# Projections from two scaled f16 parts in three products, router logits behind the out projection, and a folded threshold search, in one transformer block on one core

## The chip, the cores and the metric

One core of one Trainium2 chip runs the whole program. The metric is the device time of one execution in microseconds; the median of three executions of the kernel before is 4010.33 us.

## The reference

The block has 8 batches of 1024 rows of 256 numbers. Cut to what matters:

```python
mod = (silu(c) @ wmod).reshape(8, 6, 1, 256)
sa, ca, ga, sb, cb, gb = mod[:, 0], ..., mod[:, 5]
ga = sign(ga) * maximum(abs(ga), 0.25)          # gb likewise
h = layernorm(x) * (1 + ca) + sa
# 16 heads of 64: q, k, v = h @ w_qkv
attn = softmax(q @ k.T / 8) @ v                 # per batch and head, 1024 x 1024
x = x + ga * (concat(attn) @ w_o)
h = layernorm(x) * (1 + cb) + sb
scores = softmax(h @ router_w + router_b)       # 8192 rows, 8 experts
G, idx = top_k(scores.T, 512)                   # each expert takes its 512 best rows
h1 = relu(h[idx] @ w1 + b1)                     # 256 -> 1024
eo = h1 @ w2 + b2                               # 1024 -> 256
x = x + gb * scatter_add(eo * G, idx)
```

All inputs and outputs are f32.

## The kernel before

**Stages.** A prologue computes the modulation table and a bound on the values, normalises the first batch's rows, turns them with TensorE into h_t (feature by row) and makes the first head's q, k and values. Then comes one loop over g = 0 to 127, batch b = g // 16 and head t = g % 16; in the text the heads of a batch are counted 1 to 16, so that head 15 is t = 14 and head 16 is t = 15. After it a short tail finishes the last batch, and the second part (ffn_phase) routes the rows and computes the experts. The engines' programs are written out by hand; each engine takes its instructions strictly in the order written, and semaphores join them.

**One head.** For each of 8 tiles of 128 key rows, TensorE makes the scores in PSUM (scores_first, L1033, and scores_last, L1041, two products of 512 columns each; the tiles st_ps are used in turn), ScalarE takes the exp into prob (exp_tile, L614) and copies it to f16 as p_hi (phi_tile, L620), and GpSimd makes the f16 rest p_lo (L500). TensorE then multiplies p_hi and p_lo with the values (weighted, L1066 and L1075), VectorE adds the parts (collect, L747, L748), and GpSimd divides (L508). The q and k of a head are kept as a high part (fp32r) and a rest: ScalarE copies the high parts (high_q L580, high_k L584), VectorE subtracts (lows, L717 and L719), and SP doubles the high parts into the other 64 partitions by DMA.

**Softmax's maximum** comes one head ahead. max_tile (L1018) multiplies the high parts of the next head, 8 tiles of two halves, into the one tile max_ps; VectorE reduces each half (L734) before the half can be written again; negate (L738) follows the eighth, TensorE turns the negated maxima into a row (max_row, L1025, eight small products), ScalarE copies that row (crow, L588), and it enters the next head's scores_last through the rest of q. In ScalarE's order high_q(g + 2, 0), crow(g + 1) and high_k(g + 2, 0) stand behind the eighth exp and copy of a head, and high_q, high_k(g + 1, 1) behind the second.

**The small PSUM tile.** Everything else that TensorE produces goes through one bank, ms_ps, filled in a fixed order (number_fills): "P" the projection of one half of the rows to q and k (project, L996: f32, 128 weights of q and k together, two products of 512 columns), "V" values of four heads for two row tiles (values, L1004: f32, four products of 256 columns), "L" the turned normalised rows of the next batch (turn_norm, L958, with VectorE's modulate, L711), "T" turned heads, "O" the out projection of a row tile (project_out, L987, added by VectorE, L754 or L756), "H" turned rows for the router, and "G" the router's logits (router_logits, L972: sixteen products of 8 columns, with add_bias, L796). A fill waits until the one before it was read. A head has "P" for (g + 1, second half) behind the first weighted sum and "P" for (g + 2, first half) between the eighth max tile and the row product; heads 2 to 13 have one "V", heads 16 and 1 two; head 15 has four "L"; the router's logits stand in heads 12 and 16, from the second batch on, ahead of the sixth max tile and of the out projection.

**GpSimd and SP.** Beside p_lo and the division GpSimd normalises the next batch's rows in heads 6 and 7, the routed rows in heads 8, 9, 12 and 13, and scales w_o in heads 9 and 14. SP issues all loads, in a fixed order for each head; load_wqk brings q and k weights of one head in two DMAs of 64 KB.

**The prologue's order.** SP loads wqk of head 1, the rows (xin), wqk of head 2, then all value weights (1 MB, wv_sb). GpSimd squares the value weights (L461), TensorE sums them (L1082), VectorE finds the bound (L830 to L837), GpSimd takes the power (L542), VectorE makes it a power of two (L841 to L848) and scales wv_sb (L853).

**The second part.** The search (L1487 to L1499) finds each expert's 512th score bit by bit, 30 rounds in a hardware loop: VectorE compares all scores of all experts with the candidates (L1488), TensorE counts over the partitions with four products (L1628), and VectorE adds (L1491), tests (L1493), shifts the bit (L1495) and sets threshold and candidate (L1496, L1498). Meanwhile ScalarE copies the first expert's weights to fp32r and GpSimd makes their rests (L1401). Behind the search VectorE makes two masks (L1502, L1503), TensorE ranks, and VectorE goes on from L1508.

## Time and profile before

| | |
|---|---|
| median of 3 executions | 4010.33 us (4006.7 to 4014.28) |
| the profiled execution | 4011.71 us, span 4010.0 us |
| TensorE products | 3716.0 us busy (93%) |
| TensorE weight loads | 2734.9 us (68%) |
| VectorE | 2375.4 us (59%) |
| ScalarE | 2786.9 us (70%) |
| GpSimd | 2825.6 us (70%) |
| granted TensorE clock, mean | 0.971 of full speed |

Busy times are shares of one profiled execution. TensorE's products are pipelined, so that a product's record overlaps the next one's, and a busy TensorE is not one at its peak. In a row of the timeline "x8" means that eight instructions of a group are merged into one row; the first number is the start, the second the length. "[... <-engine]" tells how long the engine was idle before it and whose instruction ended that.

### The profile page before, as it was taken

How to read it: one execution, taken by the hardware profiler on the slowest of the kernel's cores; microseconds unless marked ns; L12 is line 12 of the kernel's file. 1: busy time of each engine (PE TensorE's matmuls, PEld its weight loads, DVE VectorE, ACT ScalarE, POOL GpSimd, SP SyncE). 2: the span in 40 equal slices, each digit the busy share in tenths (PEclk: the TensorE clock that was granted, in tenths of full speed). 3: DMA queues.
4: the chain of work that ended last, by engine and by line, in shares of the span. 5: the costliest groups of instructions: out<-in, count | busy, mean ns of one | idle time of the engine just before them, and what ended most of it. 6: DMA issues, size and time to landing. Idle time of an engine off the chain costs nothing. (4 is left out here: it accounts for less than half of the span.)

```text
span 4010.0 us, 74395 instructions
## 1 busy us (share of the span) xinstructions
PE 3716.0 (93%) x29213; PEld 2734.9 (68%) x29214; DVE 2375.4 (59%) x4645; ACT 2786.9 (70%) x3155; POOL 2825.6 (70%) x2101
## 2 busy tenths in 40 slices
PE   5999999999999999999999999999999999971687
PEld 3667777777777777777777777777777777761566
DVE  5655665565665565565665565556655555645564
ACT  2878777777777777777777677777777777740354
POOL 2787668786788678776888678766887668840454
PEclk8999999999999999999999999999999999985899
DMA  2111111111111111111111111111111111121243
GB/s 53 43 28 38 30 43 33 47 33 47 29 30 48 33 40 33 44 37 46 29 46 38 35 33 38 38 38 42 30 48 39 29 33 46 29 61 22 60 123 79
DMA packets 192366, 167.16 MB, mean 42 GB/s; under 512 B 106768, under 2 KB 162072, under 8 KB 192032
## 3 DMA queue, kind: packets, MB, share of 16 engines
q1 hardware_dynamic: 184352, 149.86, 15.0%
q0 software_dynamic: 7680, 12.72, 1.6%
...
## 5 line engine op out<-in xcount | busy, mean ns | idle before, releaser
L500 POOL TENSOR_TENSOR p_lo<-prob,p_hi 128x1024 f16<-128x1024 f32 x1020 | 2170.9, 2138 | 853.9 <-ACT p_hi L620 853.5
L734 DVE TENSOR_REDUCE row_max<-max_ps 128x1 f32<-128x512 f32 x2048 | 1312.7, 683 | 321.6 <-PE max_ps L1018 307.7
L614 ACT ACTIVATE prob<-st_ps 128x1024 f32<-128x1024 f32 x1024 | 1042.2, 1018 | 580.3 <-PE st_ps L1041 577.1
L620 ACT ACTIVATE p_hi<-prob 128x1024 f16<-128x1024 f32 x1024 | 1082.7, 1057 | 88.8 <-ACT prob L614 1.9
L1018 PE MATMUL max_ps<-k_hl,q_hh 128*128 128x512 f32 x2048 | 798.8, 455 | 36.6 <-DVE row_max L734 20.1
L1033 PE MATMUL st_ps<-q_hh,k_hl 128*128 128x512 f32 x2048 | 703.9, 435 | 0.0
L1041 PE MATMUL st_ps<-q_lc,k_h 128*128 128x512 f32 x2048 | 628.7, 398 | 17.7 <-ACT q_lc L588 0.5
L1066 PE MATMUL pv_ps<-v_all,p_hi 128*128 128x129 f16 x8144 | 633.4, 221 | 2.5 <-ACT p_hi L620 2.3
L717 DVE TENSOR_TENSOR q_lc<-ms_ps,q_hh 64x512 fp32r<-64x512 f32 x256 | 174.6, 682 | 737.2 <-ACT k_hl L584 737.2
L1066 PEld LDWEIGHTS pv_ps<-v_all,p_hi 128*128 128x128 f16 x8144 | 474.7, 98 | 122.9 <-issue 102.5
L1018 PEld LDWEIGHTS max_ps<-k_hl,q_hh 128*128 128x128 f32 x2048 | 357.4, 190 | 237.7 <-DVE row_max L734 130.0
L996 PE MATMUL ms_ps<-h_t,wqk 128*128 128x512 f32 x1024 | 494.7, 606 | 6.0 <-DVE k_hl L719 3.5
L1041 PEld LDWEIGHTS st_ps<-q_lc,k_h 128*128 128x128 f32 x2048 | 374.9, 188 | 147.8 <-issue 69.8
L1033 PEld LDWEIGHTS st_ps<-q_hh,k_hl 128*128 128x128 f32 x2048 | 361.2, 189 | 120.8 <-issue 58.9
L1075 PE MATMUL pv_ps<-v_all,p_lo 128*128 128x65 f16 x8144 | 415.3, 193 | 5.6 <-POOL p_lo L500 5.1
L1075 PEld LDWEIGHTS pv_ps<-v_all,p_lo 128*128 128x128 f16 x8144 | 342.7, 97 | 7.2 <-POOL p_lo L500 7.2
L747 DVE TENSOR_REDUCE pv_sum<-pv_ps 128x128 f32<-128x256 f32 x509 | 215.2, 423 | 181.2 <-PE pv_ps L1075 177.0
L996 PEld LDWEIGHTS ms_ps<-h_t,wqk 128*128 128x128 f32 x1024 | 184.6, 190 | 139.5 <-issue 123.4
L1004 PE MATMUL ms_ps<-wv_sb,h_t 128*128 128x256 f32 x1024 | 244.3, 382 | 0.0
L987 PE MATMUL ms_ps<-wo_sb,heads_t 128*128 128x256 f32 x944 | 234.4, 393 | 6.9 <-ACT h_t L603 2.7
L1004 PEld LDWEIGHTS ms_ps<-wv_sb,h_t 128*128 128x128 f32 x1024 | 196.0, 191 | 30.9
L508 POOL TENSOR_TENSOR heads<-pv_sum,pv_inv 128x128 f32<-128x128 f32 x512 | 206.7, 404 | 10.2 <-DVE pv_inv L748 10.2
...
## 6 DMA issues: line engine op xcount, KB each, us to landing
q_hh<-q_hh SPq DMA_DIRECT2D x256, 128.0 KB, 2.2
k_h<-k_hl SPq DMA_DIRECT2D x128, 256.0 KB, 2.9
wqk<-in_L_attn_w_qkv_dram SPq DMA_DIRECT2D x256, 64.0 KB, 2.2
...
```

Source lines behind the costliest of these rows:

```text
L500: nc.gpsimd.tensor_tensor(p_lo[:, n % RP, :], prob[:, n % RB, :], p_hi[:, n % RP, :], ALU.subtract).then_inc(plo_ok, 1)
L614: nc.scalar.activation(prob[:, n % RB, :], st_ps[n % 2][:], ACT.Exp, scale=SCALE).then_inc(exp_ok, 1)
L620: nc.scalar.activation(p_hi[:, n % RP, :], prob[:, n % RB, :], ACT.Copy).then_inc(phi_ok, 1)
L734: nc.vector.tensor_reduce(row_max[:, i, h:h + 1], max_ps[:, half_cols(h)], AX.X, ALU.max).then_inc(max_red, 1)
L987: mm = nc.tensor.matmul(ms_ps[:, 0:D], heads_t[:, a * (NP // 2) + i, tile_cols(q)], wo_sb[:, a, i, :], start=(i == 0), stop=(i == NP // 2 ...
L996: mm = nc.tensor.matmul(ms_ps[:], wqk[g % 2][:, kt].rearrange("p a n -> p (a n)"), h_t[:, kt, half_cols(h)], start=(kt == 0), stop=(kt == ...
L1004: mm = nc.tensor.matmul(ms_ps[:, i * HG * N:(i + 1) * HG * N], h_t[:, kt, tile_cols(2 * f + i)], wv_sb[:, kt, (gi % 4) * HG:(gi % 4 + 1) * ...
L1018: mm = nc.tensor.matmul(max_ps[:, half_cols(h)], q_hh[u][:, tile_cols(i)], k_hl[u][:, half_cols(h)], start=True, stop=True)
L1033: nc.tensor.matmul(st_ps[j % 2][:, half_cols(h)], k_hl[g % 2][:, tile_cols(j)], q_hh[g % 2][:, half_cols(h)], start=True, stop=False)
L1041: mm = nc.tensor.matmul(st_ps[j % 2][:, half_cols(h)], k_h1[g % 2][:, tile_cols(j)], q_lc[g % 2][:, half_cols(h)], start=False, stop=True)
L1066: nc.tensor.matmul(o, p_hi[:, (n + kb) % RP, tile_cols(q)], v_all[gi % 2][:, kb, g % HG, 0:VHI], start=(kb == 0), stop=False)
L1075: mm = nc.tensor.matmul(o[:, 0:VLO], p_lo[:, (n + kb) % RP, tile_cols(q)], v_all[gi % 2][:, kb, g % HG, 0:VLO], start=False, stop=(kb == N ...
```

## The change

- **Projections and values.** Rows and weights of q, k and v are multiplied by powers of two and split into a high and a low f16 part; each product is the sum of three (high with high, low weights with high rows, high weights with low rows). Thus "P" has six products of 512 columns and "V" twelve of 256.
- **Rows.** modulate scales and writes back into ms_ps, ScalarE copies the high part (norm_high), VectorE subtracts for the low part (norm_low), and only then is the bank free. In ScalarE's order of head 15 the four copies stand behind the fourth, fifth, sixth and seventh copy of probabilities.
- **Weights.** The prologue loads all weights of q, k and v first and the rows behind them, sums their squares (ScalarE), computes three scales, makes the f16 parts (ScalarE and VectorE), and SP stores those of q and k to DRAM, from where load_w16 brings 128 KB a head in one DMA.
- **Scales undone.** The exp takes its scale from a one-column tile (exp_scale), and so do the value copies (v_back).
- **Router logits** stand behind the seventh max tile, and so behind the out projection, and their addition behind the out projection's on VectorE.
- **Search.** The scores are turned so that each expert has 16 partitions of 512 scores (four turns, a copy, four DMAs); a round is one comparison with its sum (accum_out), one product of one column, a test, and two small steps; the 30 rounds are written out. The threshold is turned back behind it.
- **First expert's weight rests** go from GpSimd to VectorE, behind the masks.

```diff
-            def load_wqk(g):
-                u, t = g % 2, g % H
+            def load_w16(g):
+                u = g % 2
                 if g >= 2:
                     sp.wait_ge(ms_full, filled("P", g - 2, 1))
-                for a in range(2):
-                    sp.dma_start(wqk[u][:, :, a, :],
-                                 w_qkv[t, a].rearrange("(t p) n -> p t n", p=PART)).then_inc(wqk_ld[u], 16)
+                src = w16_all[:, g] if g < 2 else w16_dram[g % H].rearrange("p (s t m) -> p s t m", s=2, t=KT)
+                sp.dma_start(w16[u][:], src).then_inc(w16_ld[u], 16)
...
-            load_wqk(0)
+            for t in range(KT):
+                sp.dma_start(wv_raw[:, t], w_qkv[:, 2, t * PART:(t + 1) * PART, :].rearrange("h p n -> p h n")).then_inc(wv_ld, 16)
+                for a in range(2):
+                    sp.dma_start(wqk_raw[:, t, :, a, :], w_qkv[:, a, t * PART:(t + 1) * PART, :].rearrange("h p n -> p h n")).then_inc(wqk_ld, 16)
...
-            load_wqk(1)
-            for t in range(KT):
-                sp.dma_start(wv_sb[:, t], w_qkv[:, 2, t * PART:(t + 1) * PART, :].rearrange("h p n -> p h n")).then_inc(wv_ld, 16)
...
+            sp.wait_ge(w16_lo, 2)
+            load_w16(0)
+            load_w16(1)
+            sp.dma_start(w16_dram.rearrange("h p m -> p h m"), w16_all.rearrange("p h s t m -> p h (s t m)")).then_inc(w16_st, 16)
...
+            sp.wait_ge(w16_st, 16)
...
+                                     ms_ps[:].rearrange("p (k h n) -> p k h n", k=2, n=N), ACT.Copy,
+                                     scale=v_back[:, 0:1]).then_inc(vhi_ok, 1)
+
+            def norm_high(b, i):
+                kt, h = i % 2, i // 2
+                act.wait_ge(h_mod_ok, b * (2 * KT) + i + 1)
+                nc.scalar.activation(h_hi[:, kt, half_cols(h)], ms_ps[:], ACT.Copy).then_inc(hhi_ok, 1)
...
-                nc.scalar.activation(prob[:, n % RB, :], st_ps[n % 2][:], ACT.Exp, scale=SCALE).then_inc(exp_ok, 1)
+                nc.scalar.activation(prob[:, n % RB, :], st_ps[n % 2][:], ACT.Exp, scale=exp_scale[:, 0:1]).then_inc(exp_ok, 1)
...
+            act.wait_ge(scale_ok, 3)
+            for kt in range(KT):
+                nc.scalar.activation(w16_all[:, :, 0, kt, :], wqk_raw[:, kt].rearrange("p h a n -> p h (a n)"), ACT.Copy,
+                                     scale=scales[:, 1:2]).then_inc(w16_ok, 1)
+            nc.scalar.activation(wv_hi[:], wv_raw, ACT.Copy, scale=scales[:, 1:2]).then_inc(wv_ok, 1)
...
-                nc.vector.tensor_scalar(h_t[:, kt, half_cols(h)], ms_ps[:], mod_t[:, KT + kt, b:b + 1], mod_t[:, kt, b:b + 1],
-                                        ALU.mult, ALU.add).then_inc(ms_free, 2)
+                nc.vector.tensor_scalar(ms_ps[:], ms_ps[:], mod_h[:, KT + kt, b:b + 1], mod_h[:, kt, b:b + 1],
+                                        ALU.mult, ALU.add).then_inc(h_mod_ok, 1)
+
+            def norm_low(b, i):
+                kt, h = i % 2, i // 2
+                dve.wait_ge(hhi_ok, b * (2 * KT) + i + 1)
+                nc.vector.tensor_tensor(h_lo[:, kt, half_cols(h)], ms_ps[:], h_hi[:, kt, half_cols(h)],
+                                        ALU.subtract).then_inc(ms_free, 2)
...
-                nc.vector.tensor_tensor(v_all[gi % 2][:, 2 * f:2 * f + 2, :, N + 1:2 * N + 1],
-                                        ms_ps[:].rearrange("p (k h n) -> p k h n", k=2, n=N),
-                                        v_all[gi % 2][:, 2 * f:2 * f + 2, :, 0:N], ALU.subtract).then_inc(ms_free, 2)
+                nc.vector.scalar_tensor_tensor(out=v_all[gi % 2][:, 2 * f:2 * f + 2, :, N + 1:2 * N + 1],
+                                               in0=ms_ps[:].rearrange("p (k h n) -> p k h n", k=2, n=N), scalar=v_back[:, 0:1],
+                                               in1=v_all[gi % 2][:, 2 * f:2 * f + 2, :, 0:N],
+                                               op0=ALU.mult, op1=ALU.subtract).then_inc(ms_free, 2)
...
+            step(nc.vector.tensor_scalar(scales[:], scales[:], SAFE, None, ALU.mult))
+            power_of_two(scales[:])
+            step(nc.vector.tensor_scalar(scales[:, 0:2], scales[:, 0:2], 2.0 ** -30, 2.0 ** 30, ALU.max, ALU.min))
...
+            nc.vector.tensor_tensor(v_back[:], both[:], scales[:, 2:3], ALU.mult).then_inc(scale_ok, 1)
+            nc.vector.scalar_tensor_tensor(out=exp_scale[:], in0=both[:], scalar=SCALE, in1=both[:],
+                                           op0=ALU.mult, op1=ALU.mult).then_inc(scale_ok, 1)
...
+            for kt in range(KT):
+                dve.wait_ge(w16_ok, kt + 1)
+                nc.vector.scalar_tensor_tensor(out=w16_all[:, :, 1, kt, :], in0=wqk_raw[:, kt].rearrange("p h a n -> p h (a n)"),
+                                               scalar=scales[:, 1:2], in1=w16_all[:, :, 0, kt, :],
+                                               op0=ALU.mult, op1=ALU.subtract).then_inc(w16_lo, 1)
...
-                if logits_of(g):
-                    add_bias(*logits_of(g))
+                    norm_low(next_norm(g), 3)
                 if more:
                     reduce_max(g + 1, 5)
                 if projected_out(g):
                     add_out(*projected_out(g))
+                if logits_of(g):
+                    add_bias(*logits_of(g))
...
             def project(g, h):
...
                 if h == 0:
-                    pe.wait_ge(wqk_ld[g % 2], 32 * (g // 2 + 1))
-                for kt in range(KT):
-                    mm = nc.tensor.matmul(ms_ps[:], wqk[g % 2][:, kt].rearrange("p a n -> p (a n)"), h_t[:, kt, half_cols(h)],
-                                          start=(kt == 0), stop=(kt == KT - 1))
+                    pe.wait_ge(w16_ld[g % 2], 16 * (g // 2 + 1))
+                for i, (part, rows) in enumerate(((0, h_hi), (1, h_hi), (0, h_lo))):
+                    for kt in range(KT):
+                        mm = nc.tensor.matmul(ms_ps[:], w16[g % 2][:, part, kt, :], rows[:, kt, half_cols(h)],
+                                              start=(i == 0 and kt == 0), stop=(i == 2 and kt == KT - 1))
                 mm.then_inc(ms_full, 1)
...
             def values(gi, f):
...
+                heads_of = slice((gi % 4) * HG, (gi % 4 + 1) * HG)
                 for i in range(2):
-                    for kt in range(KT):
-                        mm = nc.tensor.matmul(ms_ps[:, i * HG * N:(i + 1) * HG * N], h_t[:, kt, tile_cols(2 * f + i)],
-                                              wv_sb[:, kt, (gi % 4) * HG:(gi % 4 + 1) * HG, :].rearrange("p h n -> p (h n)"),
-                                              start=(kt == 0), stop=(kt == KT - 1))
+                    for j, (rows, w) in enumerate(((h_hi, wv_hi), (h_hi, wv_lo), (h_lo, wv_hi))):
+                        for kt in range(KT):
+                            mm = nc.tensor.matmul(ms_ps[:, i * HG * N:(i + 1) * HG * N], rows[:, kt, tile_cols(2 * f + i)],
+                                                  w[:, kt, heads_of, :].rearrange("p h n -> p (h n)"),
+                                                  start=(j == 0 and kt == 0), stop=(j == 2 and kt == KT - 1))
                 mm.then_inc(ms_full, 1)
...
-                if logits_of(g):
-                    router_logits(*logits_of(g))
                 if more:
                     max_tile(g + 1, 5)
                 if projected_out(g):
                     project_out(*projected_out(g))
                 if more:
                     max_tile(g + 1, 6)
+                if logits_of(g):
+                    router_logits(*logits_of(g))
                 if turned_late(g) is not None:
...
+            def load_groups(i):
+                rows_of = PART // GP // (E // 2) * GP
+                sp.dma_start(by_group[i * rows_of:(i + 1) * rows_of, :].rearrange("p (r n) -> p r n", n=PART),
+                             by_block[:, i, :]).then_inc(group_ld, 16)
+
+            sp.wait_ge(block_ok, 1)
+            for i in range(E // 2):
+                load_groups(i)
             for e in range(2):
...
+            act.wait_ge(block_mm, 1)
+            nc.scalar.activation(by_block[:], a_ps[0][:].rearrange("p (i n) -> p i n", n=PART), ACT.Copy).then_inc(block_ok, 1)
...
+            dve.wait_ge(group_ld, 16 * (E // 2))
+            for i in range(TOP_BIT + 1):
+                last = i == TOP_BIT
+                nc.vector.tensor_scalar(mask[:, 0].rearrange("p e n -> p (e n)"), by_group[:], cand[:].bitcast(F32), None,
+                                        ALU.is_ge, ALU.add, accum_out=cnt[:]).then_inc(cnt_in, 1)
+                if not last:
+                    nc.vector.tensor_scalar(trial[:], thr[:], 1 << (TOP_BIT - 1 - i), None, ALU.bitwise_or).then_inc(bs, 1)
                 dve.wait_ge(cnt_mm, i + 1)
-                nc.vector.tensor_reduce(cnt[:], c_ps[:, 0:E * CHUNK].rearrange("p (e n) -> p e n", n=CHUNK), AX.X, ALU.add).then_inc(bs, 1)
-                dve.wait_ge(bs, i * STEP_BS + 1)
-                nc.vector.tensor_scalar(flag[:], cnt[:], float(TK), None, ALU.is_ge).then_inc(bs, 1)
-                dve.wait_ge(bs, i * STEP_BS + 2)
-                nc.vector.tensor_scalar(bit[:], bit[:], 1, None, ALU.logical_shift_right).then_inc(bs, 1)
-                nc.vector.copy_predicated(thr[:], flag[:], cand[:]).then_inc(bs, 1)
-                dve.wait_ge(bs, i * STEP_BS + 4)
-                nc.vector.tensor_tensor(cand[:], thr[:], bit[:], ALU.bitwise_or).then_inc(bs, 1)
-                dve.wait_ge(bs, i * STEP_BS + 5)
-
-            thr_bc = thr[:].bitcast(F32).unsqueeze(2).to_broadcast([PART, E, NB])
+                nc.vector.tensor_scalar(flag[:], c_ps[:, 0:1], float(TK), float(1 << (TOP_BIT - i)), ALU.is_ge, ALU.mult).then_inc(bs, 1)
+                dve.wait_ge(bs, i * STEP_BS + (1 if last else 2))
+                if not last:
+                    nc.vector.tensor_tensor(cand[:], flag[:], trial[:], ALU.bitwise_or).then_inc(bs, 1)
+                nc.vector.tensor_tensor(thr[:], flag[:], thr[:], ALU.bitwise_or).then_inc(bs, 1)
+                dve.wait_ge(bs, i * STEP_BS + (2 if last else 4))
+            nc.vector.tensor_copy(by_group[:, 0:PART], thr[:].bitcast(F32).to_broadcast([PART, PART])).then_inc(bs, 1)
+            dve.wait_ge(thr_mm, 1)
+            nc.vector.tensor_copy(thr_all[:], c_ps[:, 0:PART].rearrange("p (e n) -> p e n", n=GP)[:, :, 0]).then_inc(bs, 1)
+            dve.wait_ge(bs, TOP_BIT * STEP_BS + 4)
+
+            thr_bc = thr_all[:].unsqueeze(2).to_broadcast([PART, E, NB])
             nc.vector.tensor_tensor(mask[:, 0], scores[:], thr_bc, ALU.is_gt).then_inc(mask_ok, 1)
             nc.vector.tensor_tensor(mask[:, 1], scores[:], thr_bc, ALU.is_equal).then_inc(mask_ok, 1)
 
+            for i, (raw, low, high) in enumerate(((w1_sb, w1_lo, w1_hi), (w2_sb, w2_lo, w2_hi))):
+                dve.wait_ge(w_hi_ok, i + 1)
+                nc.vector.tensor_tensor(low[0][:], raw[:], high[0][:].bitcast(F32), ALU.subtract).then_inc(w_lo_ok, 1)
...
+            pe.wait_ge(by_expert_ok, 1)
+            for i in range(E // 2):
+                mm = nc.tensor.transpose(a_ps[0][:, i * PART:(i + 1) * PART],
+                                         scores[:, 2 * i:2 * i + 2, :].rearrange("p e n -> p (e n)"), ident[:])
+            mm.then_inc(block_mm, 1)
+            pe.wait_ge(gsum, 3)
+            for i in range(TOP_BIT + 1):
                 pe.wait_ge(cnt_in, i + 1)
-
-                for n in range(0, NB, CHUNK):
-                    mm = nc.tensor.matmul(c_ps[:, 0:E * CHUNK], ones_bf[:], mask[:, 0, :, n:n + CHUNK],
-                                          start=(n == 0), stop=(n == NB - CHUNK))
-                mm.then_inc(cnt_mm, 1)
+                nc.tensor.matmul(c_ps[:, 0:1], group_sum[:].rearrange("p e n -> p (e n)"), cnt[:], start=True, stop=True).then_inc(cnt_mm, 1)
+            pe.wait_ge(bs, TOP_BIT * STEP_BS + 3)
+            nc.tensor.transpose(c_ps[:, 0:PART], by_group[:, 0:PART], ident[:]).then_inc(thr_mm, 1)
             pe.wait_ge(mask_ok, 2)
             for m in range(2):
                 src = mask[:, m].rearrange("p e n -> p (e n)")
```

## Rows read from the trace of the kernel before

**Rows 1.** Busy time per stretch: attention; engines' busy us, PEclk, DMA share, GB/s

```profile
80.00:3597.00 3517.00, 3429.74 (x27574) 2520.57 (x27572) 2095.04 (x4125) 2648.04 (x2968) 2659.79 (x1981) 0.99 0.15 37
```

**Rows 2.** Timeline of TensorE in one head

```profile
2053.78 0.61 PE L1025 MATMUL max_ps<-ident_bf,neg_max 128*1 128x128 bf16 x8
...
2058.07 1.96 PE L996 MATMUL ms_ps<-h_t,wqk 128*128 128x512 f32 x4
...
2060.80 0.63 PE L1066 MATMUL pv_ps<-v_all,p_hi 128*128 128x129 f16 x8
...
2062.74 0.63 PE L1041 MATMUL st_ps<-q_lc,k_h 128*128 128x512 f32 x2
2063.22 0.73 PE L1018 MATMUL max_ps<-k_hl,q_hh 128*128 128x512 f32 x2
```

**Rows 3.** Timeline of ScalarE and VectorE in the same head

```profile
2052.73 1.06 ACT L620 ACTIVATE p_hi<-prob 128x1024 f16<-128x1024 f32 x1
...
2054.50 1.01 ACT L588 ACTIVATE q_lc<-max_ps 1x1024 fp32r<-1x1024 f32 x1
...
2053.17 0.17 DVE L738 TENSOR_REDUCE neg_max<-row_max 128x8 bf16<-128x16 f32 x1
...
2062.47 0.69 DVE L719 TENSOR_TENSOR k_hl<-ms_ps,k_hl 64x512 fp32r<-64x512 f32 x1
```

**Rows 4.** Groups of weight loads by line: busy, mean ns, idle before, releasers

```profile
L1018 PEld LDWEIGHTS max_ps<-k_hl,q_hh 128*128 128x128 f32 x2048 | 357.4, 190 | 237.7 <-DVE row_max L734 130.0 <-issue 36.8 <-DVE k_hl L719 35.2
```

**Rows 5.** Waits of ScalarE: us in total, times, longest

```profile
ACT q_hh L580 <- PE ms_ps L996: 83.0, 63, 36.0
```

**Rows 6.** Timeline of the same batch: values on TensorE, ScalarE and VectorE

```profile
2067.09 1.89 PE L1004 MATMUL ms_ps<-wv_sb,h_t 128*128 128x256 f32 x8
...
2069.28 0.63 PE L1066 MATMUL pv_ps<-v_all,p_hi 128*128 128x129 f16 x8
...
2069.36 0.58 ACT L594 ACTIVATE v_all<-ms_ps 128x512 f16<-128x512 f32 x1
...
2070.44 0.69 DVE L727 TENSOR_TENSOR v_all<-ms_ps,v_all 128x512 f16<-128x512 f32 x1
```

**Rows 7.** Groups of ScalarE by line

```profile
L1438 ACT ACTIVATE hid<-a_ps,b_sb 128x512 f32<-128x512 f32 x64 | 44.1, 689 | 38.4 <-PE a_ps L1663 32.2 <-issue 4.0
...
L1445 ACT ACTIVATE y_t<-y_ps 128x512 f32<-128x512 f32 x16 | 9.6, 598 | 48.5 <-PE y_ps L1673 48.5
```

**Rows 8.** Timeline of heads 15 and 16 of a batch

```profile
2203.87 0.81 DVE L711 TENSOR_SCALAR h_t<-ms_ps,mod_t 128x512 f32<-128x512 f32 x1 [0.30 <-PE ms_ps L958]
...
2210.78 1.97 PE L987 MATMUL ms_ps<-wo_sb,heads_t 128*128 128x256 f32 x8 [0.31 <-DVE h_t L711]
...
2239.82 2.40 PE L972 MATMUL ms_ps<-rw_sb,h_t 128*128 128x8 f32 x16 [0.84 <-DVE v_all L727]
```

**Rows 9.** Busy time per stretch in head 16

```profile
2242.00:2246.00 4.00, 4.00 (x11) 3.24 (x11) 1.48 (x3) 0.00 (x0) 1.39 (x1) 0.50 0.01 2
```

**Rows 10.** Timeline of the prologue

```profile
15.04 2.71 DVE L700 BATCH_NORM_STATS2 stats<-xin 128x6 f32<-128x256 f32 x8 [3.73 <-DMA xin<-in_L_attn_inputs_dram]
...
19.84 3.60 POOL L461 TENSOR_TENSOR prob<-wv_sb 128x2048 f32<-128x2048 f32 x1 [17.89 <-DMA wv_sb<-in_L_attn_w_qkv_dram]
...
42.88 3.71 PE L996 MATMUL ms_ps<-h_t,wqk 128*128 128x512 f32 x4 [0.98 <-DVE h_t L711]
```

**Rows 11.** Timeline of the threshold search, its start and its end

```profile
3602.97 0.69 DVE L1488 TENSOR_TENSOR mask<-scores,cand 128x512 bf16<-128x512 f32 x1 [0.24 <-DVE cand L1484]
...
3607.13 8.95 POOL L1401 TENSOR_TENSOR w_lo<-w_sb,w_hi 128x2048 fp32r<-128x2048 f32 x2 [9.47 <-ACT w_hi L1423]
...
3611.70 4.42 DVE L1495 TENSOR_SCALAR bit<-bit 128x8 int32<-128x8 int32 x1
...
3699.75 0.69 DVE L1502 TENSOR_TENSOR mask<-scores,thr 128x512 bf16<-128x512 f32 x1 [0.31 <-DVE cand L1498]
...
3703.02 1.29 DVE L1508 COPY tot<-a_ps 128x512 f32<-128x512 f32 x2 [1.99 <-PE a_ps L1635]
```

163 lines of the change are left out of this document (117 added, 46 removed).

## The prediction

> **What bounds the kernel now.** I began with the busy time per stretch. Attention fills 80 to 3597 us, and there TensorE computes for 3430 of 3517 us [rows 1]: whatever shortens its work looks like gain. So I went on to the timeline of one head, ordered by engine, to see who starts whom. A head runs from one row product (L1025) to the next. In the head that begins at 2053.78 the first max tile (L1018) starts at 2063.22. TensorE's last product before it began at 2062.74 and takes about 0.47, so it was just free [rows 2]. But the other chain ends at the same moment. ScalarE copies the row (L588, 2054.50), then works through a k copy, exp, copy, exp, copy, and the q and k copies of the next head, each exp and each copy of probabilities about 1.05 (as L620), and VectorE's second subtraction (L719) ends at 2063.16 [rows 3]. The weight loads of L1018 stood idle 35.2 us for that subtraction, some 0.28 in each of 127 heads [rows 4]. The first 9.4 us of a head are thus set by ScalarE and VectorE as much as by TensorE; only what follows, up to the eighth score tile, is TensorE's alone. The search for the thresholds is a chain through VectorE and TensorE with nothing beside it.
>
> **The change part by part.**
> *Projections.* L996 starts at 2058.07 and L1066 at 2060.80; between them lie the projection and four one-pass products of 512 columns [rows 2]. Two such take 0.48 (L1041 to L1018) [rows 2], so four take 0.93 and the projection 1.80. Six f16 products at the same 0.233 take 1.40: 0.40 less on TensorE, 256 times. I take f16 to stream like the one-pass products, since eight f16 ones of 129 columns span 0.62 [rows 2]; the bounds are 1.3 and 1.5. But what of it counts? The half that stands ahead of the first max tile counts for nothing, since ScalarE and VectorE start that tile. The other half precedes the row product and the q copy. ScalarE's q copy waited for a projection in 63 of 256 cases, 83.0 us, of which 36.0 were the very first; one more was in the prologue [rows 5]: so in 61 heads, with 0.7 of wait each, it can gain, in the others the copy stands behind the eighth copy of probabilities anyway. The row product also needs the negated maximum, ready at 2053.34 against 2053.78 [rows 3], so at most 0.36; I take 0.3 x 61 = **-18 us** (bounds 0 and -94, all of it in every head).
> *exp with its scale from a tile.* A ScalarE instruction of 128x512 out of PSUM takes 598 ns as a plain copy (L1445) and 689 ns with a bias read from a tile (L1438) [rows 7]: 91 ns. Every exp gets such an operand. Two of them lie in the chain to the first max tile, where no idle time takes them up: 0.18 x 127 = **+23 us** (bounds 0, if the read hides in the wait, and +0.27 x 127 = +34, if the eighth exp counts too). By the Trainium skill, page ScalarE: Activation LUTs, section What ACT_TABLE_LOAD costs, each pointer operand adds about 93 ns; by that page the term would be 24, and the trace agrees for a bias.
> *Values.* L1004 at 2067.09 to L1066 at 2069.28 is 2.19; less two one-pass products it is 1.73. Twelve f16 products of 256 columns at 0.116 are 1.40: 0.33 less [rows 6]. This lies in the part that TensorE sets. But the low part follows the high copy, which ends at 2069.94, while the low part starts at 2070.44 [rows 6]: 0.5 of slack. The copy comes 0.18 later (the exp's pointer and its own), so VectorE starts 0.26 earlier, and its subtraction with a scalar costs 0.06 more. 0.22 x 128 = **-28 us** (bounds -42 and -10). GpSimd's normalising heads come nearer to their limit: **+5** (0 to 12).
> *Rows in two parts.* For 7 batches, in head 15, each of four turned tiles had one VectorE pass (L711, 0.81) before its PSUM bank was free [rows 8]. Now it needs that pass, a ScalarE copy (0.6) that stands behind a copy of probabilities, and a second VectorE pass (0.69, as L719), and VectorE is held meanwhile with its row maxima behind it. I carried head 15 (row product at 2189.85) through with these durations and the 1.05 of an exp or a copy. The second tile's pass began at 2203.87 and ended 2204.68, and that freed the bank [rows 8]. Now the first tile's low part ends at 2203.35 (its copy stands behind the fourth copy of probabilities), then come a sum of values and two row maxima, so the second tile's pass ends at 2205.9, its copy at 2206.55, its low part at 2207.3: 2.6 late. The third's ends at 2213.4, since its copy stands behind the sixth copy of probabilities, which itself waited for score tile 6, the fourth's at 2216.9. The out projection needs the fourth tile's bank, and it started at 2210.78 [rows 8]: 6.1 us later, 7 times, **+43 us** (25 to 60). What is late next are the max tiles, each for the reduction of the one before, as VectorE runs in order.
> *Router logits.* Behind the values they waited 0.84 us in head 16, and their 16 tiny products took 2.40 [rows 8] at a clock falling to half: 2242 to 2246 ran at 0.50, the 1.2 GHz level, with TensorE busy throughout [rows 9], so 2 us of work were lost there. Behind the out projection the wait for the values is gone, 0.84 in 6 batches (5 us), and with it, I take it, the drop; other batches show shorter ones, so 1.6 in 6 batches (10 us): **-15** (-17 to 0). In the order of VectorE the bias add now stands ahead of the seventh maximum, which holds the eighth max tile by 0.5; the exp and copy of the eighth score tile (2.1) cover that, as the q copy stands behind them. But the row parts leave TensorE idle for some 6 us of head 15, and the clock may fall there: 1.4 in 7 batches, **+10** (0 to 50).
> *Prologue.* 3 MB of weights now come ahead of the rows. The last megabyte of values took from 15.04, when the rows were there, to 19.84 [rows 10], 4.8 us, a rate of 0.21 MB per us; by it, and with larger pieces going faster, the rows land near 25 instead of 15. VectorE's statistics stand first in its order, so everything behind them moves, but 5.6 of the 10 are taken up by GpSimd, which squared the values (until 23.4) before it could turn the statistics round: the modulation table is 4.4 later. Then the scale steps (12 small ones, 2.5), which stood behind the turned rows, come ahead of them, ScalarE and VectorE split the weights (7), and each turned tile takes 3.5 instead of 2.1 (four: 6). The first projection moves from 42.88 [rows 10] to 62.4; f16 gives 2 back at half clock: **+18** (8 to 32). The SP queue's new 2 MB store stands ahead of the first q copies but has some 10 us until they are due. In each later head SP issues one load of 128 KB in place of two of 64 KB, one issue less ahead of the q and k copies: nothing, as these are waited for by no row that I found.
> *Search.* It runs from 3602.97 to 3699.75, 96.8 us for 30 rounds, and in that lie the two instructions that waited out GpSimd's weight parts (L1495 4.42, beside L1401 of 8.95) [rows 11]. The other 29 rounds are 3.0 each: comparison 0.69 (L1488), four products, a reduction, four small instructions and the loop's turn [rows 11]. A new round is a comparison with a sum (at most the 0.69, at best 0.43, and 0.1 to read the sum), 0.4 for a one-column product, two small instructions in series with their semaphores (0.5), and no loop: 1.45 to 1.7, in the middle 48 for 30. Before it stand four turns, a copy and four transfers (about 6), behind it the turn of the threshold (1). The weight parts on VectorE cost 4.6, of which the 2.0 between 3701.0 and 3703.02 were idle [rows 11]: 2.6. SP loads the second expert's weights only behind these parts, some 45 us later than now; they are needed after the first expert's hidden rows, and the search's end is followed by 50 us of ranking and gathering, so this costs nothing, and without that cover it would cost the load's 6 us. 96.8 - 48 - 7 - 2.6 gives **-39** (-30 to -50), the lower end if a one-column product costs no less than the four did.
> Together: -18 + 23 - 28 + 5 + 43 - 15 + 10 + 18 - 39 = -1. The profiled execution took 4011.71 us (span 4010.0), 1.4 above the median of 4010.33; and 4011.71 - 1 - 1.4 is 4009.3: I forecast 4009 for the median, own range 3985 to 4033 (the bounds above are independent, and few terms will lie at theirs). About 0.2% (8 us) is what a measurement of this kernel can tell from no change.
>
> **Rivals.**
> *TensorE sets the pace after all.* If the chain to the first max tile has slack that the rows do not show, all projections count: 0.37 x 255 = 94 instead of 18, 3933 us. For it speaks 3430 of 3517 us busy [rows 1]; against it the idle weight loads [rows 4] and the tie at 2063.2. Chance 0.10.
> *The scale operand costs nothing*, as ScalarE may read it while it waits for the scores: -23, and 12 more with the values, whose low part then starts earlier, 3974 us. The 91 ns were seen where the instruction had also waited [rows 7], which speaks against. Chance 0.13.
> *The clock falls in head 15 and stays.* The row parts leave TensorE idle in pieces of 1 to 2.5 us, and it fell in head 16 after less [rows 8, 9]. If it then stays low through half of head 16, some 14 us, TensorE loses 7 us in each of 7 batches: 49 against the 10 booked, 4048 us. It decides if the granted clock of head 16 starts at 0.5. Where TensorE waits for maxima the lower clock costs little, which speaks against. The Trainium skill, page TensorE: Matmul & The Clock Gate, section Why this matters for your kernels, also warns of idle gaps between bursts. Chance 0.20.
> *The search is not shorter*: if the sum takes its own long instruction or the rounds wait for code, the 39 go, 4048 us. Chance 0.05.
>
> **How the numbers follow.** The forecast has 0.52, of which 0.17 below 4002, 0.20 within 8 us of the median, 0.15 above 4018. Faster: 0.17 + 0.10 + 0.13 = 0.40; same 0.20; slower: 0.15 + 0.20 + 0.05 = 0.40. The range for 8 in 10 runs from 3955, short of the first rival, to 4060, past the third.
>
> **What would show it.** Right: projections of about 1.4 us and yet a longer wait of L1018's loads for the k part; exp near 1110 ns; normal heads shorter by 0.2 to 0.4 only, head 15 longer by some 6; head 16 near 30 at full clock; search of 50 us; a first projection near 63. Wrong: heads over 0.8 us shorter (first rival), exp still at 1018 ns (second), a clock of 0.5 through head 16 (third), rounds of over 2 us.

## The result and the profile after

The changed kernel takes 4023.17 us (median of 11 executions, 4018.46 to 4024.47) against 4009.21 for the kernel before beside it (11, 4006.5 to 4017.29): a ratio of 1.0032, 95% interval 1.0024 to 1.0041, so 10 to 16 us slower. The forecast was 4009, that is no change, to within the 8 us that it named as the limit of what can be told apart. The profiled execution took 4020.62 us with a span of 4018.9, 8.9 more than the span of before. All ratios below are to the kernel before on the same chip. The changed kernel itself was not timed beside the experiments on it, so I set their ratios against its 1.0032; each of the two intervals is some 3.5 us or more to either side, so that a difference from the changed kernel of 5 us or less is not clear of nothing by timing alone.

The stages in the two traces (each between two landmarks):

| stretch | before | after | difference |
|---|---|---|---|
| start to the first row product | 80.7 | 99.5 | +18.8 |
| first to last row product (127 heads) | 3451.1 | 3484.2 | +33.1 |
| last row product to the softmax of the scores | 65.2 | 64.0 | -1.3 |
| softmax to the counts of the ranking (L1508, L1642) | 105.9 | 62.5 | -43.4 |
| from there to the end | 307.0 | 308.6 | +1.7 |

The search gives 43, the prologue takes 19, and attention takes 33 where 20 was forecast. By kind of head, after less before, from the row products' starts: the 103 heads that are neither the first, nor 12, 15 or 16 of a batch: -24.0; the heads 12: +4.2; the heads 15: +58.2; the heads 16: -6.4; the first: +1.1.

**A plain head.** Busy time from the first row product to the softmax, then TensorE, ScalarE and VectorE in the head that answers to [rows 2, 3] (start, duration; in brackets the wait before it and what ended it):

```profile
99.50:3648.00 3548.50, 3320.71 (x28575) 2415.86 (x28574) 2134.26 (x4154) 2757.34 (x2996) 2666.99 (x1983) 0.99 0.14 37
```

```profile
2090.98 0.61 PE L1126 MATMUL max_ps<-ident_bf,neg_max 128*1 128x128 bf16 x8
...
2095.55 1.03 PE L1095 MATMUL ms_ps<-h_hi,w 128*128 128x512 f16 x4
...
2097.76 0.63 PE L1167 MATMUL pv_ps<-v_all,p_hi 128*128 128x129 f16 x8
...
2099.71 0.63 PE L1142 MATMUL st_ps<-q_lc,k_h 128*128 128x512 f32 x2
2100.89 0.73 PE L1119 MATMUL max_ps<-k_hl,q_hh 128*128 128x512 f32 x2 [0.55 <-DVE k_hl L785]
```

```profile
2091.98 1.01 ACT L625 ACTIVATE q_lc<-max_ps 1x1024 fp32r<-1x1024 f32 x1
...
2096.05 1.10 ACT L659 ACTIVATE prob<-st_ps,exp_scale 128x1024 f32<-128x1024 f32 x1
```

```profile
2090.76 0.17 DVE L805 TENSOR_REDUCE neg_max<-row_max 128x8 bf16<-128x16 f32 x1
...
2100.14 0.69 DVE L785 TENSOR_TENSOR k_hl<-ms_ps,k_hl 64x512 fp32r<-64x512 f32 x1
```

TensorE computes for 3321 us in place of 3430 [rows 1], 109 less, and the stretch is 32 longer. The head shows why: the fourth score tile's last product starts 8.73 after the row product (8.96 before), but the first max tile starts at 9.91 in place of 9.44 [rows 2] and now waits 0.55 for VectorE's low part of k. By the same lines a projection takes 1.28 (2095.55 to 2097.76, less 0.93 for the four other products), where the forecast had 1.40 and the kernel before 1.80. In all, the weight loads of that line wait for the low part of k 118.3 us (35.2 before [rows 4]), while ScalarE's q copy waits for projections 38 times and 31.0 us in place of 63 and 83.0, of which 36.0 were the very first [rows 5]:

```profile
PEld max_ps L1119 <- DVE k_hl L785: 118.3, 120, 2.8
```

```profile
ACT q_hh L617 <- PE ms_ps L1095: 31.0, 38, 4.3
```

```profile
L659 ACT ACTIVATE prob<-st_ps,exp_scale 128x1024 f32<-128x1024 f32 x1024 | 1135.7, 1109 | 490.3 <-PE st_ps L1142 478.4
```

exp takes 1109 ns, 91 more, which is the 91 between the two lines of [rows 7].

**Head 15** of a batch (it begins at 2228.34, as 2189.85 did before), low parts of the rows and out projection, and the busy time of a stretch of it (the column after the five engines is the granted clock):

```profile
2245.26 0.69 DVE L777 TENSOR_TENSOR h_lo<-ms_ps,h_hi 128x512 f16<-128x512 f32 x1 [0.73 <-ACT h_hi L638]
...
2251.52 0.69 DVE L777 TENSOR_TENSOR h_lo<-ms_ps,h_hi 128x512 f16<-128x512 f32 x1 [1.59 <-ACT h_hi L638]
...
2254.87 0.69 DVE L777 TENSOR_TENSOR h_lo<-ms_ps,h_hi 128x512 f16<-128x512 f32 x1 [0.73 <-ACT h_hi L638]
...
2255.71 3.75 PE L1085 MATMUL ms_ps<-wo_sb,heads_t 128*128 128x256 f32 x8 [1.75 <-DVE h_lo L777]
```

```profile
2256.00:2260.00 4.00, 4.00 (x10) 2.87 (x9) 0.85 (x3) 0.00 (x0) 0.00 (x0) 0.50 0.00 0
```

The out projection starts 27.37 after the row product in place of 20.93 [rows 8], 6.4 later (6.1 was booked). In the 6 us before it TensorE stood idle for 1.81 and 1.75, waiting for the low parts. It then runs at the 1.2 GHz level, 3.75 in place of 1.97, and from its start to the next row product it is 8.22 in place of 6.30: 1.9 more, where 1.4 was booked. With both, this head 15 is 8.4 longer.

**Head 16** of the same batch (it begins at 2263.93): out projection and logits, and the stretch behind them.

```profile
2286.40 1.97 PE L1085 MATMUL ms_ps<-wo_sb,heads_t 128*128 128x256 f32 x8 [0.44 <-DVE v_all L793]
...
2288.94 1.95 PE L1070 MATMUL ms_ps<-rw_sb,h_t 128*128 128x8 f32 x16
```

```profile
2292.00:2296.00 4.00, 4.00 (x18) 1.74 (x18) 1.84 (x4) 2.75 (x3) 1.36 (x1) 0.65 0.00 0
```

The logits wait for nothing now, and the clock still falls, between 2291 and 2292, less than 1.2 us behind them; in the same head of the kernel before it fell while they ran [rows 8, 9]. It falls in the heads 16 of five of the six batches 2 to 7, as in the first profile of the kernel before. In two batches it falls in head 12 too, where it fell in no trace that has the logits ahead of the out projection.

**Prologue and search.** VectorE's statistics of the rows, its low part of the weights and the first projection; then the first two rounds of the search, the weight parts and the first step behind them:

```profile
26.70 2.71 DVE L760 BATCH_NORM_STATS2 stats<-xin 128x6 f32<-128x256 f32 x8 [16.36 <-DMA xin<-in_L_attn_inputs_dram]
...
47.69 4.62 DVE L936 SCALAR_TENSOR_TENSOR heads_t<-heads_t,scales 128x2048 f16<-128x2048 f32 x2 [2.15 <-ACT heads_t L669]
...
64.88 1.89 PE L1095 MATMUL ms_ps<-h_hi,w 128*128 128x512 f16 x4 [2.34 <-DVE h_lo L777]
```

```profile
3658.69 0.75 DVE L1616 TENSOR_SCALAR_CACHE_REDUCE mask<-by_group,cand 128x512 bf16<-128x512 f32 x1 [5.34 <-DMA by_group<-by_block]
...
3660.25 0.75 DVE L1616 TENSOR_SCALAR_CACHE_REDUCE mask<-by_group,cand 128x512 bf16<-128x512 f32 x1
...
3705.86 4.49 DVE L1638 TENSOR_TENSOR w_lo<-w_sb,w_hi 128x2048 fp32r<-128x2048 f32 x2
3710.26 1.28 DVE L1642 COPY tot<-a_ps 128x512 f32<-128x512 f32 x2
```

The rows are there at 26.7 in place of 15.0 [rows 10], the first projection starts 22.0 later. A round takes 1.50 (all 30: 45.0, forecast 48).

### The profile page after: what moved, and what is told of

The parts are those of the page before. It is cut to its first block and busy times, and to the rows that moved or that the text cites. A ratio compares the mean times of both kernels' runs of the same rounds, so it can differ in the third digit from the quotient of the medians.

```text
span 4018.9 us, 75920 instructions
## 1 busy us (share of the span) xinstructions
PE 3598.4 (90%) x30155; PEld 2624.3 (65%) x30155; DVE 2408.3 (60%) x4691; ACT 2911.3 (72%) x3195; POOL 2825.2 (70%) x2102
## 5 line engine op out<-in xcount | busy, mean ns | idle before, releaser
L659 ACT ACTIVATE prob<-st_ps,exp_scale 128x1024 f32<-128x1024 f32 x1024 | 1135.7, 1109 | 490.3 <-PE st_ps L1142 478.4
L1134 PE MATMUL st_ps<-q_hh,k_hl 128*128 128x512 f32 x2048 | 677.0, 422 | 0.0
L1095 PE MATMUL ms_ps<-h_hi,w 128*128 128x512 f16 x1024 | 271.8, 389 | 7.5 <-DVE k_hl L785 3.5
L1085 PE MATMUL ms_ps<-wo_sb,heads_t 128*128 128x256 f32 x944 | 238.0, 397 | 21.8 <-DVE h_lo L777 11.7
L1085 PEld LDWEIGHTS ms_ps<-wo_sb,heads_t 128*128 128x128 f32 x944 | 183.5, 198 | 57.0 <-issue 32.1
L785 DVE TENSOR_TENSOR k_hl<-ms_ps,k_hl 64x512 fp32r<-64x512 f32 x256 | 177.9, 695 | 8.1
L617 ACT ACTIVATE q_hh<-ms_ps 64x512 fp32r<-64x512 f32 x256 | 148.1, 578 | 31.3 <-PE ms_ps L1095 31.0
```

The source lines that it names most:

```text
L659: nc.scalar.activation(prob[:, n % RB, :], st_ps[n % 2][:], ACT.Exp, scale=exp_scale[:, 0:1]).then_inc(exp_ok, 1)
L1085: mm = nc.tensor.matmul(ms_ps[:, 0:D], heads_t[:, a * (NP // 2) + i, tile_cols(q)], wo_sb[:, a, i, :], start=(i == 0), stop=(i == NP // 2 ...
L1095: mm = nc.tensor.matmul(ms_ps[:], w16[g % 2][:, part, kt, :], rows[:, kt, half_cols(h)], start=(i == 0 and kt == 0), stop=(i == 2 and kt = ...
L1134: nc.tensor.matmul(st_ps[j % 2][:, half_cols(h)], k_hl[g % 2][:, tile_cols(j)], q_hh[g % 2][:, half_cols(h)], start=True, stop=False)
```

## The experiments

My theory when I planned them: the change is a sum of terms that can be undone one by one, and the forecast missed by the size of one, the logits, and less by some others. The rivals stand in each expectation. Edits are against the changed kernel where nothing else is said; heads are counted from the traces as above.

**The search alone,** in the kernel before: its second half as changed.

> The kernel before with the folded search alone (and with it the weight parts of the first expert on VectorE). If the parts of the change add up as the two traces stand side by side, 43 us go between the softmax and the ranking and up to 2 come back in the experts: 3964 to 3969. The forecast's term was 39, so 3970. The rival, that the folded search only looks shorter because it starts later in the trace (its loads and code then already there, something that the longer run gave it), gives less: above 3975.

3966.8 us, ratio 0.9891 (0.9875 to 0.9907): 44 less. From the softmax to the counts of the ranking it takes 62.4 us, as in the changed kernel, and its heads are those of before. This is the fastest complete kernel of the case.

**The logits alone,** in the kernel before (the cut shows TensorE's order; the numbering of the fills and VectorE's order, with the bias add behind the out projection's, change with it):

```diff
-                if logits_of(g):
-                    router_logits(*logits_of(g))
                 if more:
                     max_tile(g + 1, 5)
                 if projected_out(g):
                     project_out(*projected_out(g))
                 if more:
                     max_tile(g + 1, 6)
+                if logits_of(g):
+                    router_logits(*logits_of(g))
```

> The kernel before with the router logits behind the out projection alone. The forecast had 15 us less (3994), as the fall of the clock in head 16 would go with the wait for the values. By the trace of the change the half clock comes back some 6 us later in the same head and there is one in head 12 in some batches: 0 to 4 less, 4005 to 4009, with a stretch of 0.5 in head 16 behind the logits. If the move does harm by itself (the bias add holds a maximum), 2 to 4 more.

4016.38 us, 1.0021 (1.0012 to 1.0030): 8 us slower (5 to 12), which none of the three cases had whole. **The kernel before once more** gives the trace that this one has to be held against:

> The kernel before once more, unchanged, as a second profile of it and a measure of what two sets of executions of one program differ by: 1.000, within 0.001. If the fall of the clock in the prologue and the first head differs from execution to execution, the first head takes 22.3 or up to 4 us more, and the five half-speed stretches in the heads 16 have other lengths; if it is fixed by the program, head 1 is 22.3 and all head 16s are as in the first profile.

4009.23 us, 0.9997 (0.9988 to 1.0007). Its second profile has a span of 4001.8, and 5.4 of the 8.2 less lie in the heads 16, which in batches 2 to 7 take 30.73 to 32.26 where the first profile had 30.73 to 33.75. The clock falls in three of these six here and in five there. The first head took 22.2 both times here, and 25.7 in the trace of the moved logits, where the clock fell in it: neither "fixed" nor "free" is right, a part of the falls comes and goes. TensorE in head 16, first in this second profile of before, then in the kernel with the moved logits:

```profile
2236.32 1.95 PE L972 MATMUL ms_ps<-rw_sb,h_t 128*128 128x8 f32 x16 [0.82 <-DVE v_all L727]
2238.72 1.97 PE L987 MATMUL ms_ps<-wo_sb,heads_t 128*128 128x256 f32 x8
```

```profile
2242.84 1.96 PE L987 MATMUL ms_ps<-wo_sb,heads_t 128*128 128x256 f32 x8 [0.18 <-DVE v_all L727]
...
2245.38 1.95 PE L972 MATMUL ms_ps<-rw_sb,h_t 128*128 128x8 f32 x16
```

The wait of 0.82 is there in one and not in the other, and the shortest head 16 is 30.74 in one and 30.75 in the other: the wait was never on the path. Over all heads 16 the two differ by 0.3. The heads 12 are 0.4 longer each and one, with a fall of the clock, 1.9: 4.4 in all, where the forecast had nothing. The clock falls in three of the six heads 16 with the moved logits, as in the second profile of before. Of the 8 us the heads 12 and 16 explain about half; the rest is not settled, as the clock at the start differs between the two profiles.

**The logits back** ahead of the out projection (the same edit the other way, with its two counterparts in the numbering and in VectorE's order):

> The changed kernel with the router logits ahead of the out projection again, as before. By the run of the move alone, which cost 8 us (5 to 12) where the forecast had 15 to gain: 4011 to 4017, against 4023 for the changed kernel. If the move only looked costly because of the clock at the start, nothing: 4019 to 4026. By the forecast, in which the move pays, 4030 or more.

4020.13 us, 1.0024 (1.0015 to 1.0033), 3 less than the changed kernel with intervals that overlap. In the trace the heads 12 give back 5.2 and the heads 15 and 16 take 5.1. The clock falls in all six heads 16 and in no head 12. So in the changed kernel the place of the logits is worth nothing that the trace shows, and some 3 by timing, not clear of nothing.

**Fewer products of the logits:** one of four row tiles in head 16, so that it leaves out the logits of the other three. That is 2 of the program's 8 products; the trace records each of these f32 products twice, 4 in place of 16. The expectation's "2 of the 16" mixes the two counts.

```diff
-                for q in range(QH):
+                for q in range(QH if a == 0 else 1):
```

> The changed kernel with 2 of the 16 products of the router logits in each head 16 (it leaves out three of the four tiles of logits there). If these products of 8 columns are what lets the clock fall in head 16, there is no stretch of 0.5 there and head 16 takes 27.8 in place of 31.5. If the gaps of head 15 do it, the stretch stays and the head is shorter by the 1.7 of the products alone, near 29.8.

A single execution, with a span of 4004.4. The heads 16 with logits take 28.9 to 29.2 in place of 31.4 to 31.7 where the clock fell in them and 30.49 where it did not, and the clock stays at 1.0 behind the products in all six:

```profile
2283.00:2287.00 4.00, 3.91 (x21) 1.98 (x21) 2.84 (x6) 2.86 (x4) 0.81 (x2) 1.00 0.00 0
```

The products are 1.3 shorter (0.61 in place of 1.95). Against the head without a fall this head is 1.6 shorter, and the fall is worth the other 1.1. So the falls in the heads 16 of batches 2 to 7 need these products: none of six with 4 of them, and two to six of six with all 16, in each trace of this document, whether they stand ahead of the out projection or behind it. What decides between two and six is not shown. The fall in head 15 stays.

**Rows in one pass:** batches 2 to 8 without their low part; ScalarE's copies and VectorE's second passes for them go too.

```diff
+                if b > 0:
+                    nc.vector.tensor_scalar(h_hi[:, kt, half_cols(h)], ms_ps[:], mod_h[:, KT + kt, b:b + 1],
+                                            mod_h[:, kt, b:b + 1], ALU.mult, ALU.add).then_inc(ms_free, 2)
+                    return
```

> The changed kernel, where batches 2 to 8 get their rows in one VectorE pass that writes the f16 high part and frees the bank at once; it leaves out the low part of these rows. If the passes in two parts made head 15 longer, first by the chain (6.4 per batch) and then by the half clock that follows it (1.9), all of 58 us goes: 3961 to 3969, head 15 near 27. If the clock falls in head 15 for another reason (the out projection), 13 of it stay: 3974 to 3980. If the copies of the low part were never what held the head, but the f16 weights' loads or the row maxima, less than 30 goes.

3959.26 us, 0.9882 (0.9866 to 0.9898), 60 less than the changed kernel. Head 15 takes 27.1, 58.5 us less over the batches, and the clock falls in none of them, so the clock's part went with the chain's. The fourth tile's only pass now frees its bank at 2215.73:

```profile
2214.93 0.80 DVE L764 TENSOR_SCALAR h_hi<-ms_ps,mod_h 128x512 f16<-128x512 f32 x1
```

That is 20.98 after the row product (2194.75); the out projection of [rows 8] began 20.93 after its own. **Both parts on VectorE** keep the low part and replace the handover to ScalarE by a third pass:

```diff
+                if b > 0:
+                    dve.wait_ge(h_mod_ok, b * (2 * KT) + i + 1)
+                    nc.vector.tensor_copy(h_hi[:, kt, half_cols(h)], ms_ps[:]).then_inc(hhi_ok, 1)
```

> The changed kernel, where VectorE makes both parts of the rows of batches 2 to 8 itself (a third pass of about 0.6 in place of the handover to ScalarE and back). If the waits for ScalarE (0.7 to 1.6 per tile in head 15) cost what the forecast booked for them, the fourth tile's bank is free 1 to 1.5 us sooner in 7 batches: 4008 to 4015 against 4022. If VectorE's own time is what holds head 15 (its row maxima stand behind), 0 to 4: 4018 to 4024, or slower.

4018.36 us, 1.0019 (1.0010 to 1.0028), 5 less; the heads 15 are 5.2 shorter in all, 0.75 each. The third pass with its gap takes 0.79, hardly other than the waits of 0.73 that it replaces; only the wait of 1.59 of the third tile got shorter. So the place of the high copy is worth 0.75 per head, and the rest is that each tile holds the one PSUM bank, and VectorE, until the low part is done. How much the waits alone cost, without a pass in their place, no run here shows.

**exp with a constant:**

```diff
-                ... ACT.Exp, scale=exp_scale[:, 0:1])
+                ... ACT.Exp, scale=SCALE * 2.0 ** -22)
```

> The changed kernel with the scale of exp written as a constant (0.125 times 2 to the power -22, its value for these inputs) in place of the operand in SBUF. If the operand's 91 ns lie twice per head in the chain to the first max tile, exp takes 1.02 again and 20 to 28 us go: 3995 to 4003. The rival, that TensorE sets the pace and the operand is covered: 0 to 6 less, 4017 to 4023.

3990.99 us, 0.9958 (0.9944 to 0.9971), 30 less than the changed kernel. That is more than expected (3995 to 4003). exp is back at 1018 ns, and the 103 plain heads are 31.5 shorter, 0.31 each. The two traces also show where it lies. On average over the heads 3, 5, 7, 9, 11 and 13 of batches 2 to 8, the first max tile starts 9.63 after the row product in the changed kernel and 9.44 here, the fifth 18.11 and 17.83, and the head ends at 26.26 and 25.98. So two operands stand ahead of the first max tile, as forecast, and one more between it and the fifth. **The correction in k** keeps that without a constant that fits only these inputs; VectorE's subtraction for the low part of k gets the same operand:

```diff
-                ... ms_ps[N:2 * N, :], ACT.Copy)
+                ... ms_ps[N:2 * N, :], ACT.Copy, scale=exp_scale[N:2 * N, 0:1])
```

> The changed kernel with exp's scale a constant again and the correction moved into the copy of k and the subtraction for its low part (two of each per head, 64x512, with an operand from SBUF). The constant alone gave 31. The operand's 0.09 on ScalarE and some 0.06 on VectorE now stand once in the chain to the first max tile and once behind the row: 19 to 30 come back, 4010 to 4021. If the price of an operand is that of exp only, or hides in the waits of the k copy, nearly all of the 31 stays: 3991 to 3997.

3994.82 us, 0.9961 (0.9948 to 0.9975), 28 less. The operand costs what it did for exp, 90 ns on the k copy (595 in the changed kernel) and 62 on the subtraction (695):

```profile
L660 ACT ACTIVATE prob<-st_ps 128x1024 f32<-128x1024 f32 x1024 | 1043.4, 1019 | 523.1 <-PE st_ps L1143 516.9 <-POOL p_lo L530 3.1
...
L786 DVE SCALAR_TENSOR_TENSOR k_hl<-ms_ps,exp_scale,k_hl 64x512 fp32r<-64x512 f32 x256 | 193.7, 757 | 8.3
...
L621 ACT ACTIVATE k_hl<-ms_ps,exp_scale 64x512 fp32r<-64x512 f32 x256 | 175.5, 685 | 6.5
```

The expectation (4010 to 4021) missed; the time lies where its rival put it. In the trace 15 of the 31 come back in the plain heads (0.15 each, the price of one copy and one subtraction, as I worked out for the first max tile), and the heads 12, 15 and 16 are 10 shorter than the changed kernel's, so that all heads together are 26 shorter. I had wrongly counted the second pair in full; why timing gives back only 2 where the plain heads give back 15 is in part the clock, which falls in six heads 12 with the constant and in one here.

**Projections with two products** (the low part of the weights left out), **and values with two** (likewise):

```diff
-                for i, (part, rows) in enumerate(((0, h_hi), (1, h_hi), (0, h_lo))):
+                for i, (part, rows) in enumerate(((0, h_hi), (0, h_lo))):
```

> The changed kernel with two of the three products in each projection (it leaves out the low part of the weights of q and k): 0.47 less on TensorE, 255 times, 119 in all. By the forecast's reading the first half of each head is set by ScalarE and VectorE, and the second half counts where the q copy waits for it: 5 to 25 less, 3997 to 4017. The rival, that TensorE sets the pace: 80 to 119 less, 3903 to 3942.

3995.94 us, 0.9969 (0.9957 to 0.9981): 25 less of 119 taken from TensorE. In the trace only 11.7 of it lie in the plain heads; 11.0 lie in the heads 12 and 16, where the clock fell in two in place of seven.

> The changed kernel with two of the three products in each pass of the values (it leaves out the low part of the weights of the values): 0.46 less on TensorE, 124 times, 57 in all. By the forecast this stretch is TensorE's, up to what VectorE's low part holds back: 30 to 57 less, 3965 to 3992. If ScalarE and VectorE set this stretch too: under 20, above 4002.

4020.52 us, 1.0028 (1.0018 to 1.0037): 2 less of 57, where 30 to 57 were expected. In the trace the plain heads are 3.2 shorter, nearly all of it in the heads 1, which have two "V", and the heads 12, where the clock fell in all batches but the first in place of two, 6.5 longer. What TensorE saves it waits for row maxima. The group of the max tile, first in the changed kernel, then here:

```profile
L1119 PE MATMUL max_ps<-k_hl,q_hh 128*128 128x512 f32 x2048 | 795.8, 453 | 128.0 <-DVE k_hl L785 69.1 <-DVE row_max L801 46.7
```

```profile
L1119 PE MATMUL max_ps<-k_hl,q_hh 128*128 128x512 f32 x2048 | 798.6, 455 | 167.9 <-DVE row_max L801 85.4 <-DVE k_hl L785 70.2
```

In the heads 3, 5, ..., 13 the third max tile starts 0.44 sooner (13.88 after the row product for 14.32), and the fifth at 18.11 in both. Between them stands VectorE's low part of the values, with the row maxima behind it, and it waits for ScalarE's high copy, which stands behind an exp and a copy of probabilities and has not moved. VectorE in head 5 of batch 5, in the changed kernel (row product at 1958.08) and then here (1959.92):

```profile
1972.90 1.29 DVE L801 TENSOR_REDUCE row_max<-max_ps 128x1 f32<-128x512 f32 x2 [1.33 <-PE max_ps L1119]
1974.28 0.75 DVE L793 SCALAR_TENSOR_TENSOR v_all<-ms_ps,v_back,v_all 128x512 f16<-128x512 f32 x1
```

```profile
1974.32 1.29 DVE L801 TENSOR_REDUCE row_max<-max_ps 128x1 f32<-128x512 f32 x2 [0.91 <-PE max_ps L1119]
1976.14 0.75 DVE L793 SCALAR_TENSOR_TENSOR v_all<-ms_ps,v_back,v_all 128x512 f16<-128x512 f32 x1 [0.53 <-ACT v_all L631]
```

The stretch of the values, which the forecast gave to TensorE, is ScalarE's and VectorE's in the changed kernel, and this is where exp's third operand counts.

**The first rows ahead of the weights:**

```diff
+            load_x(0)
             for t in range(KT):
                 sp.dma_start(wv_raw[:, t], ...)
...
-            load_x(0)
```

> The changed kernel with the first batch's rows loaded ahead of the 3 MB of weights. The statistics start near 15 again in place of 26.7. If the rows were what the prologue waited for, the first projection comes 4 to 10 us sooner than 64.9: 4013 to 4019. If the sums over the weights and the scales are then the last to come (weights there near 29, scales near 45), less than 3: 4020 to 4023.

4018.0 us, 1.0017 (1.0008 to 1.0026), 6 less, with intervals that just overlap. The statistics start at 13.62 and the first projection at 62.24, only 2.6 sooner, and the first row product 0.9 sooner; the trace shows no more than that. With the rows early, VectorE waits 8.6 us for the reciprocals from GpSimd, which stand behind the squares of the values.

**Four edits together** (k, first rows, logits back, both parts on VectorE):

> The changed kernel with four of the edits tried alone: the correction in k (28 less than the changed kernel), the first rows loaded ahead of the weights (4 to 6), the logits back in place (0 to 3), both row parts on VectorE (4 to 5). If they are separate terms, 36 to 42 less than 4022: 3980 to 3986, behind the folded search alone (3966). If they share one slack, the correction in k alone is as good: 3992 to 3997.

3983.86 us, 0.9939 (0.9926 to 0.9953). The four alone add up to 42 less (28, 6, 3, 5) and together give 37, inside what separate terms allow and outside what one shared slack does.

**The weight parts on GpSimd,** in the kernel with the folded search alone:

> The kernel before with the folded search, where GpSimd again makes the low parts of the first expert's weights beside the rounds. If the stall that the kernel before shows in two of VectorE's small instructions (3.7 and 4.4) comes with GpSimd's passes, one round is 7 to 8 longer and the 2.4 of the passes on VectorE are saved: 5 to 6 slower than the folded search with them on VectorE, 3970 to 3974. If the stall was the loop's or the code's, 2.4 faster: near 3964.

3969.38 us, 0.9904 (0.9889 to 0.9919), against 0.9891: by 3 to 5 slower, within the intervals. The trace is clear: two of VectorE's small instructions (0.16 elsewhere) wait while GpSimd's pass runs.

```profile
3608.39 1.76 DVE L1524 TENSOR_TENSOR cand<-flag,trial 128x1 int32<-128x1 int32 x1
...
3611.48 3.12 DVE L1524 TENSOR_TENSOR cand<-flag,trial 128x1 int32<-128x1 int32 x1
```

```profile
3605.62 8.97 POOL L1427 TENSOR_TENSOR w_lo<-w_sb,w_hi 128x2048 fp32r<-128x2048 f32 x2 [7.47 <-ACT w_hi L1451]
```

They cost 4.6 here and 7.8 in the kernel before (3.68 and 4.42, the second in [rows 11]), so softmax to counts is 64.65 against 62.39.

## Why the prediction was wrong

It forecast -1 and the profile shows +9, the timing +13 (10 to 16). Term by term:

| term | forecast | measured |
|---|---|---|
| router logits | -15 | -2 for all of the heads 12 and 16 in the two traces; +8 alone; 0 to +3 in the changed kernel |
| rows in two parts, with the clock | +43 +10 | +58 |
| exp's operand | +23 | +31 in the plain heads (30 timed) |
| projections, values, GpSimd | -41 | -55 in the 103 plain heads |
| prologue | +18 | +19 |
| search | -39 | -43 (-44 alone) |

**The step that failed is the router logits.** "Behind the out projection the wait for the values is gone, and with it, I take it, the drop": 5 us were booked for the one and 10 for the other. The wait went and gave nothing: head 16 takes 30.74 with it and 30.75 without. The drop did not go: the clock falls in five of six heads 16 (five and three in the two profiles of before), wait or no wait, and in none once 12 of the 16 recorded products are left out; and it reached head 12 as well. This term alone is 13 off in the traces, more than the whole miss there. In the other terms the errors nearly cancel.

*Rows in two parts.* The mechanism and the place were right, the out projection is 6.4 later for 6.1. The clock after it cost 1.9 for 1.4. Together 58 for 53, inside the bounds. The third rival is decided too: the clock fell in head 15 and was back at full when head 16 began.

*exp's operand.* 91 ns was right, and the second rival, an operand that costs nothing, is out. I had two of the eight ahead of the first max tile, 0.18 per head, and that is what the traces show (0.19); a third counts in the stretch of the values (0.09), so that these heads are 0.28 longer and all plain heads 0.31, above the bound of 0.27. The forecast had that third one only as a delay of the values' copy.

*Projections and values.* Without the operand, plain heads gain 0.54 each where the terms gave 0.32. The traces show which term was too small, on average over the heads 3, 5, ..., 13 of batches 2 to 8. From the eighth max tile to the next row product, where a projection stands, the changed kernel takes 1.97 in place of 2.33: 0.36 less in these heads, which was the forecast's limit for one head, where it took 0.3 in 61 of 127. From the first to the fifth max tile, with the constant, it takes 8.39 in place of 8.63, 0.24 less for the 0.22 of the values. But more speed would gain nothing there: dropping a third of the values' products gave 2 us of 57, so the stretch that I had as TensorE's, with ScalarE's and VectorE's part as a correction, is theirs after the change. A projection itself is 0.52 shorter, where the forecast had 0.40 and at most 0.50. That ScalarE and VectorE start the first max tile was right: 25 of a further 119 us counted in the projections, and the first rival, TensorE as the pace, is out.

*Search.* Rounds of 1.50 for 1.45 to 1.7, and the fourth rival is out; the stall was 7.8 and the weight parts cost 2.4 in its place (2.6 booked).

*The reference point.* I took the heads 16 of one profile for the program. Another profile of the same kernel is 5.4 shorter in them. A gain that lies in a clock drop which only some executions show is not one to book in full. The Trainium skill, page TensorE: Matmul & The Clock Gate, section Why this matters for your kernels, warns of idle gaps between bursts; the trace agrees for head 15, where TensorE stood idle for 1.81 us and the clock fell, and not for head 16, where it fell with TensorE busy and the wait gone. By the Trainium skill, page ScalarE: Activation LUTs, section What ACT_TABLE_LOAD costs, each pointer operand adds about 93 ns; the traces agree, with 91 on exp and 90 on the copy of k.
